# Attention and expert layer on one core: the projection stage reordered, with four slots for query and key parts

### Which function is being tuned?

```python
xn = layernorm(x)                                   # x: (8, 512, 256), float32
q = xn @ Wq.T + bq + 4 * (xn @ Aq.T @ Bq.T)         # 16 heads of 16
k = xn @ Wk.T + bk
v = xn @ Wv.T + bv + 4 * (xn @ Av.T @ Bv.T)
attn = softmax(q k^T / sqrt(16)) v                  # per batch and head
attn = attn @ Wo.T + bo
logits = xn @ router_w + router_b                   # 4096 tokens, 8 experts
top2 weights = softmax(top_k(logits, 2))
expert(t, e) = (silu(xn @ we_gate[e]) * (xn @ we_up[e])) @ we_down[e]
out = x + attn + sum over the two experts of weight * expert
```

### What does the change do?

Tokens lie four to a partition, in loads, stores and scratch alike (`(p t)` for `(t p)`), so that a partition's part of a batch is 4 KB in a row. The router's eight columns are appended to the value weights and one product gives both; ScalarE copies them out together, and the routing reads them from that copy. Queries and keys of batch f - 1 are computed while the values and the routing of batch f are done, and those of the last batch after the loop. Their parts have four slots, one for each m, in the storage of the stacked operands of head groups 1 and 2, which are loaded after all stores have landed. The loop over batches is unrolled, the output bias is computed later, and the rows of ones in the stacked operands are written by DMA near the end of the experts instead of by GpSimd at the start.

```diff
+VR = C + E
-        qk_hi = sb("qk_hi", [P, 2, T], F32R)
-        qk_lo = sb("qk_lo", [P, 2, T], F32R)
+        wvr_s = sb("wvr_s", [P, CC, VR])
+        qk_st = stack[:, 1:3, :, :].rearrange("p g j n -> p (g j n)").rearrange("p (m l n) -> p m l n", m=4, l=2)
...
         def rows_of(dram, a):
-            return dram[bass.ds(a * T, T), :].rearrange("(t p) c -> p t c", p=P)
+            return dram[bass.ds(a * T, T), :].rearrange("(p t) c -> p t c", p=P)
...
@@ sync: store_qk and the batch's order @@
-                for part, src in ((0, qk_hi), (1, qk_lo)):
+                for part in range(2):
                     sp.dma_start(qk_scr[m % 2, 8 * (m // 2):8 * (m // 2) + 8, part, :, bass.ds(a * T, T)],
-                                 src[:, m % 2, :].bitcast(F32)).then_inc(qk_out[m % 2], 16)
+                                 qk_st[:, m, part, :].bitcast(F32)).then_inc(qk_out[m], 16)
...
+            def project(f, s, more):
                 if more:
-                    expert_weights(a + 1)
...
+                    expert_weights(f + 1)
+                if more < 2:
+                    qk_landed(1)
+                    load_stack(0, 0, (1 - more,))
+                sp.wait_ge(v_copied, TT * f + TT)
+                settle(sp)
+                sp.dma_start(rows_of(v_scr, f), v_out_st[:, :, 0:C]).then_inc(v_out, 16)
+                if has_back(f):
+                    store_qk(f - 1, 0)
+                    store_qk(f - 1, 1)
+                if more == 3:
+                    sp.wait_ge(ln_done, TT * f + 2 * TT)
+                    settle(sp)
+                    load_x(f + 3, 1 - s)
+                if has_back(f):
+                    store_qk(f - 1, 2)
+                    store_qk(f - 1, 3)
+            def finish_projections(a, s):
+                load_table()
+                for m in range(4):
+                    store_qk(a, m)
...
@@ tensor @@
+            def values_and_logits(f, s):
+                pe.wait_ge(xnT_done, 2 * f + 2)
                 for t in range(TT):
+                    wait_if(pe, v_copied, TT * f + (t - 1))
                     for k in range(CC):
-                        last = pe.matmul(rt_ps[:, E * t:E * t + E], xnT[:, s, k, P * t:P * t + P], rw_s[:, k, :],
+                        last = pe.matmul(v_ps[:, t % 2, 0:VR], xnT[:, s, k, P * t:P * t + P], wvr_s[:, k, :],
                                          start=(k == 0), stop=(k == CC - 1))
...
+            def project(f, s, more):
+                values_and_logits(f, s)
+                if has_back(f):
+                    queries_keys(f - 1, 1 - s, 0)
+                    queries_keys(f - 1, 1 - s, 1)
+                else:
+                    output_bias()
+                    pe.wait_ge(prep_done, 4)
+                ranks(f)
...
+                if has_back(f):
+                    queries_keys(f - 1, 1 - s, 2)
+                    queries_keys(f - 1, 1 - s, 3)
+                if more:
+                    transpose_x(f + 1, 1 - s)
...
@@ scalar @@
+            def high_part(a, m):
+                act.wait_ge(qk_full, 4 * a + (m + 1))
+                wait_if(act, qk_out[m], 32 * a)
+                act.activation(qk_st[:, m, 0, :], p_ps[:, m % 2, :], ACT.Identity,
+                               bias=bias_qk[:, m % 2, m // 2:m // 2 + 1]).then_inc(hi_done, 1)
+            def project(f, s, more):
+                wait_if(act, v_out, 16 * f)
+                wait_if(act, logits_done, f)
+                for t in range(TT):
+                    act.wait_ge(v_full, TT * f + (t + 1))
+                    act.copy(v_out_st[:, t, :], v_ps[:, t % 2, 0:VR]).then_inc(v_copied, 1)
+                if has_back(f):
+                    high_part(f - 1, 0)
+                    high_part(f - 1, 1)
+                weight_exp(f)
+                if has_back(f):
+                    high_part(f - 1, 2)
+                    high_part(f - 1, 3)
+                if more:
+                    copy_xnT(f + 1, 1 - s)
+                    weights_high(f + 1)
...
@@ vector @@
             def route(a):
-                dve.wait_ge(rt_full, a + 1)
-                dve.tensor_tensor(logits[:, :, :], rt_ps[:, 0:TT * E].rearrange("p (t e) -> p t e", t=TT), rb_all[:, :, :],
-                                  ALU.add).then_inc(logits_done, 1)
+                dve.wait_ge(v_copied, TT * a + TT)
+                dve.tensor_tensor(logits[:, :, :], v_out_st[:, :, C:VR], rb_all[:, :, :], ALU.add).then_inc(logits_done, 1)
...
+            def project(f, s, more):
+                route(f)
                 if more >= 2:
-                    statistics(a + 2, s)
-                low_part(a, 0)
+                    statistics(f + 2, s)
+                if has_back(f):
+                    low_part(f - 1, 0)
                 if more >= 2:
-                    moments_of(a + 2, s)
-                low_part(a, 1)
+                    moments_of(f + 2, s)
+                if has_back(f):
+                    low_part(f - 1, 1)
                 if more:
-                    normalise(a + 1, 1 - s)
-                rank(a)
+                    normalise(f + 1, 1 - s)
+                rank(f)
                 if more == 0:
                     table()
-                low_part(a, 2)
-                low_part(a, 3)
+                if has_back(f):
+                    low_part(f - 1, 2)
+                    low_part(f - 1, 3)
                 if more:
-                    weights_low(a + 1)
+                    weights_low(f + 1)
...
```

More of the change, by code:

```diff
@@ L123, in lora_attention_moe @@
         consts = sb("consts", [P, C_END])
-        wq_s, wk_s, wv_s, wo_s = (sb(n, [P, CC, C]) for n in ("wq_s", "wk_s", "wv_s", "wo_s"))
-        rw_s = sb("rw_s", [P, CC, E])
+        wq_s, wk_s, wo_s = (sb(n, [P, CC, C]) for n in ("wq_s", "wk_s", "wo_s"))
+        wvr_s = sb("wvr_s", [P, CC, VR])
         aq_s, bqT_s, av_s, bvT_s = (sb(n, [R, C]) for n in ("aq_s", "bqT_s", "av_s", "bvT_s"))
@@ L137, in lora_attention_moe @@
         wd_hi = sb("wd_hi", [P, E, CC, C], F32R)
-        work = sb("work", [P, 28 * C])
+        work = sb("work", [P, 28 * C + TT * E])
         x_in = work[:, 0:2 * TT * C].rearrange("p (s t c) -> p s t c", s=2, t=TT)
@@ L142, in lora_attention_moe @@
         xnT = work[:, 4 * TT * C:4 * TT * C + 4 * T].rearrange("p (s k n) -> p s k n", s=2, k=CC)
-        v_out_st = work[:, 4 * TT * C + 4 * T:5 * TT * C + 4 * T].rearrange("p (t c) -> p t c", t=TT)
+        v_out_st = work[:, 4 * TT * C + 4 * T:4 * TT * C + 4 * T + TT * VR].rearrange("p (t c) -> p t c", t=TT)
         stats = sb("stats", [P, TT, 6])
@@ L217, in lora_attention_moe @@
         yt = tiles_at(10 * C, 2, C)
-        xgT = qk_hi[:, :, :].rearrange("p s (l n) -> p s l n", l=2)
-        hidT = qk_lo[:, :, :].rearrange("p s (l n) -> p s l n", l=2)
+        xgT, hidT = (sb(n, [P, 2, 2, C], F32R) for n in ("xgT", "hidT"))
         ident, tri, ones = (consts[:, c:c + P] for c in (C_ID, C_TRI, C_ONE))
@@ L232, in lora_attention_moe @@
         p_ps, a_xt_ps, v_ps = s_ps[:, 0:2, :], s_ps[:, 2:4, :], st_ps[:, 0:2, :]
-        rt_ps, rk_ps = o_ps, misc
-        prep_ps = [misc, o_ps, p_ps[:, 0, :], p_ps[:, 1, :]]
+        ct_ps, rk_ps = o_ps, misc
+        prep_v, prep_rb, prep_q, prep_bo = misc, o_ps, p_ps[:, 0, :], p_ps[:, 1, :]
         gu_ps, dn_ps, xt_ps, ht_ps = s_ps[:, 0:2, :], s_ps[:, 2:4, :], st_ps[:, 0:2, :], [o_ps, misc]
@@ L247, in lora_attention_moe @@
         w_in, staged_in, whi_done, wlo_done = sems("w_in", "staged_in", "whi_done", "wlo_done")
-        settled, bvw, setup = sems("settled", "bvw", "setup")
+        settled, bvw, k_ones_in = sems("settled", "bvw", "k_ones_in")
         prep_full, prep_done = sems("prep_full", "prep_done")
@@ L252, in lora_attention_moe @@
         axt_full, xnT_done, qk_full, hi_done, lo_done = sems("axt_full", "xnT_done", "qk_full", "hi_done", "lo_done")
-        qk_out = sems("qk_out0", "qk_out1")
+        qk_out = [sem(f"qk_out{m}") for m in range(4)]
         v_full, v_copied, v_out = sems("v_full", "v_copied", "v_out")
-        rt_full, logits_done, route_chain, route_ready = sems("rt_full", "logits_done", "route_chain", "route_ready")
+        logits_done, route_chain, route_ready = sems("logits_done", "route_chain", "route_ready")
         rk_full, row_done, rank_chain, egap_done, pos_ready = sems("rk_full", "row_done", "rank_chain", "egap_done", "pos_ready")
@@ L276, in lora_attention_moe @@
         STACK_DMAS = 8
-        SETUPS = 2
         NEWTON = 3
@@ L304, in wait_if, with projections, has_back @@
                 eng.wait_ge(signal, value)
[L306 to L312, removed]
+        def projections(eng, body, last):
+            for a in range(B):
                 body(a, a % 2, min(3, B - 1 - a))
+            last(B - 1, (B - 1) % 2)
+        def has_back(f):
+            return f > 0
         def zero_pads(eng, experts):
@@ L361, in store_qk, with qk_landed, load_stack @@
                 settle(sp)
-                for part, src in ((0, qk_hi), (1, qk_lo)):
```

(155 more changed lines are left out.)

### What did one profiled run look like?

One profiled execution on the slowest core, in us unless ns is written; L12 is line 12 of the kernel. 1 busy time (PEld: TensorE's weight loads), 2 busy tenths in 40 slices (PEclk: granted clock), 3 DMA queues, 4 the chain that ended last, 5 costly groups with the idle time before them and its releaser, 6 DMA issues.

```text
span 844.4 us, 18608 instructions
## 1 busy us (share of the span) xinstructions
PE 745.8 (88%) x5074; PEld 433.8 (51%) x5075; DVE 602.9 (71%) x1241; ACT 418.0 (50%) x865; POOL 254.3 (30%) x311
## 2 busy tenths in 40 slices
PE   2967766675699999999589999999999999999997
PEld 2644444441388888888433344443444444344443
DVE  5655545545477777777377998989899898989941
ACT  0232222231033333333134786868778686877874
POOL 4254444434000000000004540533608153360814
PEclk9999887888599999999855999999999999999999
DMA  5377777776523333333715352464554446455320
GB/s 175 115 234 221 209 206 210 203 209 190 164 92 103 102 106 99 102 103 105 153 60 108 85 148 71 101 148 115 125 126 117 98 102 147 114 125 126 70 72 25
DMA packets 86168, 109.43 MB, mean 130 GB/s; under 512 B 12244, under 2 KB 61430, under 8 KB 86134
## 3 DMA queue, kind: packets, MB, share of 16 engines
q1 hardware_dynamic: 79414, 91.71, 39.4%
q0 software_dynamic: 6144, 16.79, 8.1%
q10 hardware_dynamic: 576, 0.52, 0.2%
HBM read 63.36 MB, written 45.09 MB: 128 GB/s over the span
## 4 chain that ended last, share of the span: by engine, by line
PE 72%; DMA 15%; DVE 5%; SPq 4%; issue 2%; ACT 2%; POOL 0%; ACTq 0%; DVEq 0%; POOLq 0%
PE o_ps L764 18%; PE s_ps L708 18%; PE st_ps L752 15%; DMA qk_scr<-qk_lo 13%; PE s_ps L664 7%; PE st_ps L654 3%; PE st_ps L639 2%; SPq L363 2%; PE st_ps L692 2%; SPq L378 1%; DVE qk_lo L953 1%; ACT qk_hi L834 1%; DVE work L947 1%; PE st_ps L646 1%; PE o_ps L723 1%
## 5 line engine op out<-in xcount | busy, mean ns | idle before, releaser
L905 ACT ACTIVATE probs<-st_ps 128x512 f32<-128x512 f32 x512 | 278.2, 597 | 119.4 <-PE st_ps L752 114.2
L1127 DVE TENSOR_REDUCE nmax<-s_ps 128x2 f32<-128x1024 f32 x256 | 312.1, 1225 | 24.2 <-PE s_ps L664 21.6
L764 PE MATMUL o_ps<-probs,v_aug 128*32 128x256 f32 x2048 | 169.5, 404 | 0.2 <-ACT probs L905 0.2
L752 PE MATMUL st_ps<-stack 50*128 50x512 f32 x512 | 146.1, 514 | 1.3 <-DVE work L1157 0.5
L664 PE MATMUL s_ps<-stack 48*128 48x512 f32 x512 | 119.7, 436 | 8.5 <-issue 5.0
L1224 POOL COPY v_aug<-v_st 128x256 f32<-128x256 f32 x32 | 12.6, 400 | 320.3 <-DMA v_st<-v_scr 211.5
L752 PEld LDWEIGHTS st_ps<-stack 50*128 50x128 f32 x512 | 58.9, 189 | 93.7 <-ACT probs L905 45.0
L708 PE MATMUL s_ps<-wgu_hi,qk_hi 128*128 x288 | 104.5, 403 | 0.2 <-DVE qk_hi L1137 0.2
L764 PEld LDWEIGHTS o_ps<-probs,v_aug 128*32 128x32 f32 x2048 | 41.0, 109 | 95.8 <-ACT probs L905 52.4
L862 ACT ACTIVATE work<-s_ps 128x256 f32<-128x256 f32 x72 | 27.6, 383 | 118.6 <-PE s_ps L708 118.6
L1201 POOL DMA_INDIRECT xg_scr<-work,pos_b x64 | 63.9, 998 | 65.6 <-DVE pos_b L996 47.5
(11 more groups left out here) (147 smaller groups left out, 1022.7 us busy)
## 6 DMA issues: line engine op xcount, KB each, us to landing
stack<-qk_scr SPq DMA_DIRECT2D x128, 128.0 KB, 3.0
work<-xg_scr SPq DMA_DIRECT2D x72, 128.0 KB, 2.0
yg_scr<-work SPq DMA_DIRECT2D x72, 128.0 KB, 1.7
work<-in_x SPq DMA_DIRECT2D x16, 512.0 KB, 4.0
qk_scr<-qk_hi SPq DMA_DIRECT2D x32, 256.0 KB
qk_scr<-qk_lo SPq DMA_DIRECT2D x32, 256.0 KB
stack<-qk_scr SPq DMA_DIRECT2D x128, 64.0 KB, 3.1
v_scr<-work SPq DMA_DIRECT2D x8, 512.0 KB
```

The costliest lines, as they stand in the source:

```text
L752: pe.matmul(st_ps[:, RING_BANK[(g, n)], :], stack[rows, g, 1, T * j + P * t:T * j + P * t + P], stack[rows, g, 0, T * j:T * j + T], start= ...
L764: last = pe.matmul(o_ps[32 * j:32 * j + 32, n:n + T // 2], v_aug[:, g, t, j, :], probs[:, t % 2, T * j + n:T * j + n + T // 2], start=(t = ...
L905: act.activation(probs[:, t % 2, T * j:T * j + T], st_ps[:, RING_BANK[(g, n)], :], ACT.Exp, scale=float(D) ** -0.5).then_inc(exp_done, 1)
L1127: dve.tensor_reduce(nmax[:, g % 2, :, k], s_ps[:, h:h + 2, :], X, ALU.max, negate=True).then_inc(max_done, 1)
```

### How long did it take before?

| what | value |
|---|---|
| time, median of 3 runs | 850.68 us (848.76 to 857.15) |
| the profiled execution's own time | 846.45 us |
| its span in the trace | 844.4 us |
| PE busy over the span | 745.8 us (88%) |
| DVE, ACT, POOL busy | 71%, 50%, 30% |
| chain that ended last, by engine | PE 72%, DMA 15%, DVE 5%, SyncE's queue 4% |
| share of the chain on the stores of the low parts | 13% |

### What was expected?

No engine was taken to set the first stage's pace; waits for two store slots did, with DMA and TensorE limits behind. From 850.7 us, 26 for batches and about 4 at the start came off: 820 us, range 805 to 838.

### Faster or slower?

The edit saved 0.75% of the run time.

The changed kernel takes 846.41 us, median of 20 runs (841.47 to 856.49), against 853.95 us for the kernel before (20 runs). The ratio is 0.9925, with a 95% interval of 0.9902 to 0.9948: faster by 0.75%, where about 30 us, 3.5%, were forecast. Some executions run over 1.5% longer than the fastest of their kernel; they stand in the medians here, and the ratios leave them out. The profiled execution has a span of 841.1 us.

A forecast was written before the change was run, and what follows sets the result against it.

The forecast's parts named there:

- shorter batches: First stage: a batch falls from 23.0 to an estimated 19.3 us, 7 x (23.0 - 19.3) = 26 us.
- the start: Before the first values: output bias and separate router products leave the way, about 4 us.
- the new tail: After the batch loop: last batch's queries and keys, with table and scatter running beside them, so nothing was counted.
- a floor of 15.9 us: First stage: DMA engines busy 69.1%, 15.9 us of a batch's 23.0; the same bytes must still move.
- should nearly vanish: ScalarE's 101.2 us wait for query and key stores nearly goes with four slots, but is not returned in full.
- other limits in TensorE and VectorE: Per batch: TensorE 12.2 us plus about 3 for transposes and ranks; VectorE's order stands before the next batch's transposes.
- Experts and attention, forecast as unchanged: After the first stage: experts and attention do the same work.
- the rival named as the strongest: First stage: stores, not slots, limit; batches stay 23 us, tail adds about 10, 860 us; slower by over 1%: 0.03.

### Why was the prediction wrong?

The direction was right and the size was not: 820 us with a range from 805 to 838 was forecast, 846.41 was measured. The forecast's 30 us were 26 from shorter batches and 4 from the start, with nothing set against them for the new tail, in which the last batch's queries and keys are computed after the loop. In the traces the batches gave 15.5 us and the start 4.2, and the tail took 16.9 back: 2.8 us were left at the first expert product.

**The main cause.** The first stage is held by the stores of the query and key parts, and these run, as far as the packets in flight show, on about half of the 16 DMA engines. Their destination in the scratch tensor is 8 heads of 16 rows, with the high or low part in between, so the outermost dimension is 8. Over 80 us of both traces no more than 10 of their 2 KB packets were in flight at once, and with another layout up to 21. The change touched slots and order and left these stores as they were: over 40 to 180 us the DMA engines moved 213 GB/s before and 216 after, at the same share of 0.73. With only the scratch tensor laid out anew, so that the same stores write one run of 128 rows, the changed kernel took 801.87 us instead of 846.41, and the kernel before, with its two slots and old order, took 798.85 us instead of 850.9. With that layout, the ratios of the two to the kernel before are 0.944 and 0.9434: the rebuilt order is worth nothing that can be measured there.

**The steps that failed: the limit behind the wait, and the tail.** The prediction took the DMA engines to be busy 69.1%, made of that a floor of 15.9 us in a batch of 23.0, and put the new batch at 19.3 us. It measured 20.8. The share is a mean over 16 engines. Worked out from packet times over 80 us of the trace after, as an estimate that gives these stores eight engines and all else 16, eight engines had 83 us of work and the other eight 35; a stage with a share of 0.7 was full. With the stores' layout changed, the batch took 16.3 us in the changed kernel and 16.8 in the kernel before. Leaving out the stores of the low parts, 8.4 MB, brought the first expert product 38.2 us forward, with the stage's order in place.

**The wait that "should nearly vanish".** ScalarE's wait for stores fell from 101.2 to 30.8 us, and the prediction rightly did not count all of that. But it looked for other limits in TensorE and VectorE. What came up was in part the same queue under another name: the landing of scatters, for which VectorE waited 19.2 us before normalising, where it had not waited before. With the four slots alone put into the kernel before, ScalarE waited 60.0 us for the store of the values instead. A wait that wanders from transfer to transfer when a buffer is added is a sign that the queue behind them is full. The slots weren't worthless in that queue, though: alone they took 838.64 us against 854.09 for the kernel before, ratio 0.9808 (0.9742 to 0.9874), which is more than the whole change gave. Not all of that is the slots: in the trace of that run the first expert product comes 5.0 us earlier, about what the start alone gave (4.8).

**The tail, which was counted as nothing.** The prediction held that the table and the scatter run beside the last batch's queries and keys, so that these cost nothing. The last logits came 19.7 us earlier, but from there to the first expert product it took 53.6 us instead of 36.7: a term of 16.9 us, more than the batches gave. Queries and keys run a batch later, so 16 of the 64 stores of their parts are issued behind the last logits instead of 8, and they stand in the same full queue. Without the low parts' stores the changed kernel's tail was 36.2 us. With all stores in the new layout it was 38.6 us in the changed kernel and 29.0 in the kernel before: about 7 of the 16.9 us went with the layout, and 9.6 stayed with the changed order, which bought last logits only 7.4 us earlier. So the stores lengthen the tail; that it is the later queries and keys alone, and no other part of the changed order, that keep the 9.6 us was not isolated. The order of issues is a small part: with zero rows ahead of the last parts, and the last stores behind the first tile loads, the tail was 49.5 us.

**Right by luck.** The first logits came at 24.1 us instead of 28.3, the 4 us of the sum, but not for the sum's reason, that the output bias and the separate router products leave the way. With the four slots and the late rows of ones alone, and bias and router as before, they came at 23.5 us. What left the way is GpSimd's fill of the rows of ones, which the change moved to the end of the experts: beside it, VectorE's first four normalising instructions took 7.96 us, and 1.38 without it. The kernel before with only the new layout keeps the fill, and its first logits stay at 28.3 us.

**What was right.** Experts and attention, forecast as unchanged: from the first expert product to the end 618.6 us before and 618.1 after. And the rival named as the strongest, that the stores and not their slots are the limit, came nearest to the mechanism. It saw a tail of about 10 us, where 16.9 were measured; its time, 860 us, missed because it left the batch at 23.0 us, where 20.8 were measured.

### What carries over to other kernels?

A mean DMA share of 0.7 is no proof of room: look at how many packets of each size are in flight, and at the outermost dimension of each store, before a wait on a transfer is put down to the number of buffers. Where the engines under a transfer are full, a buffer more mostly moves the wait: here the four slots, with the late rows of ones, gave 15 us, and the stores' layout alone 52 us. If halving the bytes of one transfer at unchanged order moves the end by their share, lay that transfer out first and reorder afterwards. And what a change puts behind a loop is a term of the sum: count the bytes that it leaves for the tail.

### What did the runs show of the hardware?

- Stores of 256 KB from 128 partitions to a destination of 8 x 16 rows showed at most 10 packets in flight over 80 us; the same bytes and packets written to 128 rows showed up to 20, and the rate over 40 to 180 us rose from 216 to 269 GB/s. The shortest issue of such a store fell from 598 to 332 ns.
- Larger packets gave little by themselves: the median packet of 1 KB took 46 ns, one of 2 KB 84 ns and one of 4 KB 159 ns on an engine, so by these medians four tokens in one packet instead of four packets save 4 x 46 - 159 = 25 ns in 184.
- TensorE's mean granted clock over 40 to 180 us was 0.84 of full speed in the changed kernel, where it was busy 98.0 us, and 0.88 with its stores in the new layout, where it was busy 108.9; in the kernel before 0.85 and 0.90, busy 95.0 and 114.6. The engine that transfers kept waiting longer was also granted less.
- VectorE's first four normalising instructions took 7.96 us beside GpSimd's fill of the rows of ones, and 1.38 us without it.
